# Order of VectorE's and TensorE's work around the rounding of y in a fused decoder layer

## The diff under test

Four things move. (1) On VectorE, in turns with a coming chunk, the small sums of its statistics (`joined`) come after the maxima of y (`k_scale_y`) instead of before. (2) Unit 0's scan, four instructions, is split in two and the rounding of y (`k_round_y`) stands between the halves. (3) On TensorE, `k_down` starts its eight first products when the first copy of the transposed y is there, instead of waiting for both. (4) In `ending`, the last chunk's rounded layer norm (`k_round`, `k_quantized`) comes before chunk k's store, maxima and last Hadamard products, the last chunk's four butterfly stages of tile 1 all come before the maxima of its tile 0, and chunk k's second store comes behind both. In the turn with no chunk ahead, one product of the cross attention stands behind `f_spread`.

```diff
--- before.py
+++ after.py
@@ -786,7 +786,7 @@
                         group(ps[:], [(xqT[:, c, i * P:i * P + P], wx[:, c, 512 * f:512 * f + 512]) for c in range(KC)]
                               ).then_inc(done, 1)
 
-            def k_hadamard(n, i):
+            def k_hadamard(n, i, parts=range(3)):
 
                 def turned(j):
                     if j % 2 == 0:
@@ -807,14 +807,17 @@
                         last = mm(ps[:, a * P:a * P + P], hT[:, j % 2, a * P:a * P + P], had, start=True, stop=True)
                     last.then_inc(done, 1)
 
-                turned(0)
-                turned(1)
-                product(0)
-                turned(2)
-                product(1)
-                turned(3)
-                product(2)
-                product(3)
+                if 0 in parts:
+                    turned(0)
+                    turned(1)
+                    product(0)
+                if 1 in parts:
+                    turned(2)
+                    product(1)
+                if 2 in parts:
+                    turned(3)
+                    product(2)
+                    product(3)
 
             def k_y_turned(n, i):
                 pe.wait_ge(s["qb_done"], CT * n + i + 1)
@@ -829,12 +832,13 @@
 
             def k_down(n, i):
                 wd = wf[:, 2, :].rearrange("p (f o) -> p f o", f=NF)
-                for k in range(2):
-                    pe.wait_ge(*read_out("back", n, "yT", i, k))
                 job = use("back", n, "dn", i)
                 pe.wait_ge(job.freed, job.before)
-                ps, done = job.bank, job.full
-                group(ps[:], [(qT[:, f, :], wd[:, f, :]) for f in range(NF)]).then_inc(done, 1)
+                for f in range(NF):
+                    if f % (NF // 2) == 0:
+                        pe.wait_ge(*read_out("back", n, "yT", i, f // (NF // 2)))
+                    last = mm(job.bank[:], qT[:, f, :], wd[:, f, :], start=(f == 0), stop=(f == NF - 1))
+                last.then_inc(job.full, 1)
 
             def ending(k, n):
                 k_quantized(k)
@@ -858,8 +862,9 @@
                 k_y_turned(k, 0)
                 k_attend(n, 1, range(4, 8))
                 k_down(k, 0)
-                k_hadamard(k, 1)
+                k_hadamard(k, 1, range(0, 2))
                 k_quantized(n)
+                k_hadamard(k, 1, range(2, 3))
                 k_gate_up(n, 0, range(0, 4))
                 k_gate_up(n, 1, range(0, 4))
                 k_y_turned(k, 1)
@@ -936,9 +941,11 @@
                 if quantize_now:
                     fold_values(7)
                 if cross_now:
-                    k_attend(k, 1, range(4, 8))
+                    k_attend(k, 1, range(4, 7 if cross_last else 8))
                 if scan:
                     f_spread(n)
+                if cross_last:
+                    k_attend(k, 1, range(7, 8))
                 if quantize_now:
                     fold_scores(7)
                 if ahead:
@@ -1268,9 +1278,11 @@
                 k_y_turned(k, 0)
                 deviation(n, sk, "b", 2, 1)
                 normalised(n, sk, "b", 2, 1, xs[:, h, :, :], xn2)
-                k_hadamard(k, 1)
+                k_hadamard(k, 1, range(0, 1))
                 k_round(n)
+                k_hadamard(k, 1, range(1, 2))
                 k_quantized(n)
+                k_hadamard(k, 1, range(2, 3))
                 k_silu(n, 0, range(0, 2))
                 k_round_y(k, 1)
                 k_silu(n, 0, range(2, 4))
@@ -1516,10 +1528,13 @@
                 ve.wait_ge(s[f"aggr_{side}"], 5 * (per * n + k) + 4)
                 v.scalar_tensor_tensor(var, csum, 1.0 / D, mdif, ALU.mult, ALU.add).then_inc(q, 1)
 
-            def stats(n, chunk):
+            def x_moments(chunk):
                 b, h = chunk
                 ve.wait_ge(s[f"x_in{h}"], 16 * b + 16)
                 moments(sf, "f", xin[h], range(CT))
+
+            def stats(n, chunk):
+                x_moments(chunk)
                 joined(n, sf, "f", 1, 0)
 
             def scale_shift(n, t, side, per, k):
@@ -1588,9 +1603,13 @@
                                        tmp.rearrange("p a t -> p (a t)"), 1.0, ps[:], ALU.add, ALU.mult
                                        ).then_inc(free, 1)
 
-            def f_states(n, b, h, u):
+            def f_states(n, b, h, u, rows=range(4)):
+                f_first(n, b, h, u)
+                f_rows(n, u, rows)
+
+            def f_first(n, b, h, u):
                 decay = use("front", n, "decay")
-                m, S = u // 4, state[u % 2]
+                S = state[u % 2]
                 if u == 0:
                     ve.wait_ge(s["mixed_k"], 2 * n + 2)
                     ve.wait_ge(s["mixed"], 8 * n + 8)
@@ -1612,9 +1631,15 @@
                     v.tensor_reduce(S[:, :, 0], carry[:, u, :].unsqueeze(2), AX.X, ALU.add).then_inc(s["s0_set"], 1)
                 ve.wait_ge(s["kv_ready"], 8 * n + u + 1)
                 ve.wait_ge(s["s0_set"], 8 * n + u + 1)
-                for vv in range(4):
+
+            def f_rows(n, u, rows):
+                decay = use("front", n, "decay")
+                m, S = u // 4, state[u % 2]
+                for vv in rows:
                     last = v.tensor_tensor_scan(S[:, vv, 1:C + 1], decay.bank[:, C * m:C * m + C], vrep(n, u)[:, vv, :],
                                                 S[:, vv, 0:1], ALU.mult, ALU.add)
+                if rows[-1] < 3:
+                    return
                 if u < 7:
                     last.then_inc(s["scanned"], 1)
                 else:
@@ -1802,20 +1827,19 @@
                 joined(n, sk, "b", 2, 1)
                 scale_shift(n, sk, "b", 2, 1)
                 k_scales(n)
+                k_round(n)
                 k_out(k, hk, 0)
                 k_scale_y(k, 1)
-                k_round(n)
                 k_gated(n, 0, range(0, 2))
                 k_round_y(k, 1)
                 k_gated(n, 0, range(2, 4))
                 for stage in range(4):
                     k_butterfly(n, 0, stage)
                     k_gated(n, 1, range(stage, stage + 1))
-                k_out(k, hk, 1)
-                for stage in range(3):
+                for stage in range(4):
                     k_butterfly(n, 1, stage)
                 k_scale_y(n, 0)
-                k_butterfly(n, 1, 3)
+                k_out(k, hk, 1)
                 k_round_y(n, 0)
                 k_scale_y(n, 1)
                 k_round_y(n, 1)
@@ -1961,16 +1985,19 @@
                     last_quantized(0)
                     last_quantized(1)
                 elif coming:
-                    stats(number(coming), coming)
+                    x_moments(coming)
                 if fold_now:
                     clamped(0, 0, 4096)
                 if back:
                     k_scale_y(k, 1)
-                if ahead:
-                    f_states(p, *ahead, 0)
+                if coming and not quantize_now:
+                    joined(number(coming), sf, "f", 1, 0)
+                if ahead:
+                    f_states(p, *ahead, 0, range(0, 2))
                 if back:
                     k_round_y(k, 1)
                 if ahead:
+                    f_rows(p, 0, range(2, 4))
                     f_bonus(p)
                     f_outputs(p, ahead[1], 0)
                 if ahead:
```

## The computation

```python
def bitlinear(x, w):                       # act_quant: 8 bits per token by its absmax; weight_quant: ternary
    return einsum('bsh,oh->bso', act_quant(x), weight_quant(w))
def h_bitlinear(x, w):                     # fwht: normalised Walsh-Hadamard transform over 2048
    return einsum('bsh,oh->bso', act_quant(fwht(x)), weight_quant(w))
def ffn(x, w_gate, w_up, w_down):
    return h_bitlinear(silu(bitlinear(x, w_gate)) * bitlinear(x, w_up), w_down)

# x: (4, 512, 512); attn is a recurrence over tokens: S = S * decay + k v, o = r (S + bonus k v)
x = x + attn(layernorm(x))                 # 32 heads, decays from the data, group norm, gate
x = x + cross_attention(layernorm(x), ctx_512)   # 16 heads over 64 context tokens
x = x + ffn(layernorm(x))
```

## Where the time went without the edit

| | before |
|---|---|
| median of 3 runs | 1162.28 us (1160.05 to 1162.68) |
| the profiled execution | 1160.59 us, span 1158.8 us |
| TensorE (PE) busy | 1046.3 us, 90% |
| VectorE (DVE) busy | 885.1 us, 76% |
| ScalarE (ACT) busy | 573.0 us, 49% |
| GpSimd (POOL) busy | 316.4 us, 27% |
| chain that ended last | PE 55%, DVE 22%, issue 9%, ACT 6%, DMA 5% |

### Its profile

How to read it: one execution, slowest core, us unless ns; L and a number is a source line. 1 busy time by engine, 2 the same in 40 slices (tenths; PEclk the granted TensorE clock), 3 DMA queues, 4 the chain that set the end, 5 groups by cost and what they waited for, 6 DMA issues and landing times.

```text
span 1158.8 us, 15401 instructions
## 1 busy us (share of the span) xinstructions
PE 1046.3 (90%) x5048; PEld 628.8 (54%) x5078; DVE 885.1 (76%) x1503; ACT 573.0 (49%) x1262; POOL 316.4 (27%) x212
## 2 busy tenths in 40 slices
PE   6968988499999999899999999999999999889785
PEld 4546546344674467545763467447744676345444
DVE  3338957997798788787898779877897878756674
ACT  3352457345554456354645464455544564466444
POOL 0015322442215312352045213522154124401000
PEclk9879998799999999999999999999999999989898
DMA  9975977442016300532035202620162006212000
GB/s 338 412 256 156 283 267 294 99 119 74 20 35 166 109 19 20 130 92 91 12 81 145 91 1 55 182 73 19 26 175 104 6 19 149 100 43 73 1 19 19
DMA packets 64147, 126.64 MB, mean 109 GB/s; under 512 B 6336, under 2 KB 39360, under 8 KB 60096
## 3 DMA queue, kind: packets, MB, share of 16 engines
q1 hardware_dynamic: 62048, 110.92, 31.3%
q10 hardware_dynamic: 2016, 14.68, 3.7%
HBM read 71.05 MB, written 20.97 MB: 79 GB/s over the span
## 4 chain that ended last, share of the span: by engine, by line
PE 55%; DVE 22%; issue 9%; ACT 6%; DMA 5%; POOL 2%; SPq 1%; DVEq 0%; ACTq 0%; POOLq 0%
PE bank L499 32%; PE bank L761 4%; DVE work L1616 4%; PE bank L807 3%; PE bank L622 3%; DVE work L1744 3%; DMA work<-in_ffn 2%; PE bank L682 2%; PE bank L513 2%; DVE work L1743 2%; POOL work L2028 1%; DVE st L1753 1%; DVE work L1727 1%; PE bank L798 1%; DVE work L1544 1%
## 5 line engine op out<-in xcount | busy, mean ns | idle before, releaser
L499 PE MATMUL bank<-work,wp 128*128 128x256 f32 (+2 forms) x960 | 225.9, 390 | 4.6 <-DVE work L1544 2.6
L499 PEld LDWEIGHTS bank<-work,wp 128*128 128x128 f32 (+2 forms) x960 | 174.2, 185 | 48.8 <-issue 16.4
L499 PE MATMUL bank<-wf,work 128*128 128x512 bf16 x738 | 169.6, 382 | 14.3 <-issue 7.1
L2005 POOL TENSOR_TENSOR work<-work 128x512 f32<-128x512 f32 x64 | 70.5, 1122 | 388.0 <-DVE work L1571 388.0
L2014 POOL TENSOR_TENSOR work<-work 128x1024 f32<-128x1024 f32 x60 | 144.5, 2412 | 109.4 <-DMA work<-work 109.4
L1616 DVE TENSOR_TENSOR_SCAN work<-bank,work 128x256 f32<-128x256 f32 x240 | 160.6, 733 | 8.1 <-POOL work L2014 1.8
L499 PEld LDWEIGHTS bank<-wf,work 128*128 128x128 bf16 x768 | 72.6, 98 | 106.1 <-issue 9.6
L761 PE MATMUL bank<-gv,work 128*128 128x512 f32 x256 | 119.2, 604 | 2.6 <-ACT work L1189 2.1
L499 PE MATMUL bank<-gv,work 128*128 128x512 f32 x256 | 117.3, 602 | 0.2
L1177 ACT ACTIVATE work<-bank,st 128x64 f32<-128x64 f32 x256 | 76.2, 323 | 70.2 <-DVE st L1677 69.9
L1744 DVE TENSOR_TENSOR work<-work 128x1024 f32<-128x1024 f32 (+1 forms) x80 | 82.1, 1026 | 0.0
(11 more groups left out here) (162 smaller groups left out, 1548.9 us busy)
## 6 DMA issues: line engine op xcount, KB each, us to landing
work<-work SPq DMA_DIRECT2D x240, 128.0 KB, 2.5
gv<-g_scratch SPq DMA_DIRECT2D x16, 1024.0 KB, 5.7
gv<-v_scratch ACTq DMA_DIRECT2D x14, 1024.0 KB, 5.0
wf<-in_pairs SPq DMA_DIRECT2D x7, 1792.0 KB, 8.6
v_scratch<-wf SPq DMA_DIRECT2D x64, 128.0 KB, 6.6
g_scratch<-gv SPq DMA_DIRECT2D x8, 1024.0 KB, 8.6
xin<-in_x SPq DMA_DIRECT2D x8, 512.0 KB, 3.5
work<-in_ffn SPq DMA_DIRECT2D x1, 4096.0 KB, 27.0
```

The source lines that it names most:

```text
L499: last = mm(dst, l, r, start=(n == 0), stop=(n == len(pairs_) - 1), **kw)
L2005: g.tensor_tensor(a, a, xT[:, 2 * j:2 * j + 2, 1:C + 1], ALU.add).then_inc(s["mixed"], 1)
```

## On the chip

Run time went down by 1.6%.

| | before | after |
|---|---|---|
| median | 1161.87 us (1160.05 to 1162.68, 4 runs) | 1143.74 us (1141.01 to 1144.58, 4 runs) |
| ratio | | 0.9842, 95% interval 0.9821 to 0.9863 |
| profiled span | 1158.8 us | 1139.2 us |
| PE / DVE / ACT busy | 1046.3 / 885.1 / 573.0 us | 1039.7 / 875.1 / 572.3 us |

The account below looks back on a forecast made before the run. It took PE to be on the chain through the rest of the steady turn, held up only by its waits for y; 8 (steady turns) + 4.5 (ending) + 1.5 (down) = 14 us less, so 1148 us, range 1139 to 1156.

Parts of the forecast that it names:

- y would come 2.5 us earlier: Steady turns: sums behind the maxima and rounding after two scan pieces bring y of the second tile about 2.5 us earlier.
- PE could take back only its wait: Steady turns: PE regains only what it waited for y; such waits sum to 8.7 us in 5 cases, 8 counted.
- The stretched small sum: Steady turn, L1513: a tiny sum of the next statistics took 2.32 us beside a GpSimd product, making y's rounding late.
- The count of turns: Steady turns: six turns, most of six times 1.4 us regained by PE, counted as 8 us.
- The layer norm moved forward in the ending: Ending: last chunk's rounded LN ready near 1089, two products still in front, gate work starts about 4.5 us earlier.
- The butterflies and the late store: Ending: four butterflies before tile 0's maxima cost 1.3 us more; L1775's store no longer stops DVE, which waited 1.39 us.
- Down from the first copy: Down starting with the first copy saves 1 us of a wait like L499's 1.63 us, once or twice: 1.5 us.
- The forecast for the ending, 6.0 us: Ending: net about 4.5 us from layer norm, butterflies and store, plus 1.5 us from down starting with the first copy.
- The strongest counter-case: Rounding inside unit 0's scan delays scans that bind the following turn, six times 1.2 to 2 us: about 1168; slower 0.03.

## Looking back

### Why the prediction was right, and which of its steps missed

**The main cause: in five steady turns PE waited 1.5 to 1.9 us for y of the older chunk's second tile, and the change takes that wait away.** (y is what the Hadamard products give; it is rounded by ScalarE and then VectorE, and PE transposes the result.) I forecast 1148 us, 1139 to 1156, faster; it came out at 1143.74 us against 1161.87, 18.1 us less. Of this the five turns are 1.9 us each (122.3 us a turn before, 120.4 after), some 9.5 us. Either of the two moves in VectorE's order does more than half of it alone. With only the small sums of the next chunk's statistics moved behind the maxima of y, the ratio is 0.9949 [0.9931, 0.9966], 5.9 us less, and a turn 121.0 us. With only the rounding moved into the scan it is 0.9960 [0.9945, 0.9976], 4.6 us less, and a turn 121.3 us. They feed one wait, through two engines in turn. With the sums alone ScalarE rounds early and VectorE comes late from its scan (wait left: 0.45 us); with the rounding alone VectorE is on the spot and ScalarE is late (0.75 us). With both nothing is left. The forecast that y would come 2.5 us earlier and that PE could take back only its wait was right: counted from the transposes of tile 0, VectorE's rounding starts 17.2 us later and not 19.8.

**The stretched small sum is real; I had read it from one turn.** A sum over 128x2 elements took 2.32 us because it started at 586.30, just behind a GpSimd product that started at 586.24 and ended at 588.60, as the sum did. It took 2.32 us in all five turns. Moved behind the maxima it starts when no GpSimd product runs and takes 0.15 us. Elsewhere in the kernel before, a sum of the same line and size took 1.23 us: it started at 279.59, beside GpSimd products that ended at 280.80. Three of the four maxima of y, which are reduces, now overlap with the GpSimd product, and they keep their 0.69 us. The Trainium skill, "SBUF — State Buffer", section "Who interferes with whom", says that a tensor_tensor with both inputs in SBUF contends with GpSimd's reads, that the one that issues first holds the shared port pair, and that tensor_reduce never contends on this chip. The traces agree in both: 2.32 us against 0.15 us, and 0.69 us unchanged.

**The count of turns was wrong, and its size too low.** I took six turns at about 1.4 us, 8 in all. It is five at 1.9. The sixth turn has no coming chunk, hence no sums, and it never waited; it is 118.6 us before and after. Its rows in the kernel before, free of the wait, were a control that could have been read in advance:

```profile
958.39 2.09 ACT L1242 ACTIVATE work<-work,wp,st 128x2048 f32<-128x2048 f32 x1 [1.64 <-DVE st L1760]
...
962.86 1.06 PE L826 MATMUL bank<-identb,work 128*128 128x128 bf16 x16
```

ScalarE stands idle 1.64 us before the rounding here, not the 3.45 us of the turns with sums, just as in these turns of the kernel after. From the transposes of tile 0 to those of tile 1 this turn takes 19.2 us, as every turn of the kernel after; the five before it take 20.9 to 21.3 us.

**The layer norm moved forward in the ending: 4.5 us forecast, by a path that failed.** The last chunk's rounded layer norm was to be ready early, near 1089 us, and the gate work to start 4.5 us earlier. The norm is ready at that point, but the gate work starts only 3.2 us earlier, and 2.2 us with this move alone. The forecast left out that the norm now stands ahead of chunk k's store on VectorE, and that PE waits for this store: 3.30 us, before 0.91 us. It also had no term for the clock. Before, PE stood idle for 3.39 and 1.52 us ahead of the gate work, and its first 5 us were granted 0.70; without these waits they are granted 1.00 (all three profiles with the new order; 0.64 to 0.76 in the five with the old one). That gives 1.2 us in the kernel after, and so ScalarE's rounding of chunk k's tile 1 comes 4.5 us earlier after all. With the move alone it comes 3.6 us earlier and the time is 2.8 us less (0.9976 [0.9956, 0.9995]); the difference is that eight Hadamard products ran at a lower granted clock in one profile (2.08 us) than in the other (1.16 us), behind the same wait of 2.68 us.

**The butterflies and the late store: this step of the sum failed.** I set 1.3 us lost against 1.39 us of a wait removed, and called it even. With only these two put back into the kernel after, the ending is 121.1 us long and not 123.2: they cost 2.1 us, 1.5 us of it up to the rounding of the last chunk's tile 0. The price of a butterfly stage ahead of the maxima was too low: its four instructions take 2.42 us by the rows. And the wait it saves was counted twice, here and with down: VectorE waited 1.39 us for a down's result, and starting down from the first copy, alone, leaves 0.52 us of that (with the layer norm moved alone it is still 1.40 us). With the other edits in, the wait saved is 0.53 us. The time could not show this difference (0.9851 [0.9815, 0.9888] against 0.9842 [0.9821, 0.9863]); only the traces do, one for each kernel.

**Down from the first copy: 1.5 us forecast, 1.8 us in the trace.** Alone it gives 0.9981 [0.9956, 1.0006], which is not clear of zero. In the steady turns it gives nothing (122.3 us with it), as other products stand between the transposes and down.

**The forecast for the ending, 6.0 us, came near the measured 5.6 us in part by luck.** The layer norm and down alone gave 3.6 and 1.8 us, and the butterflies took 2.1 us back: 3.3 us. Most of the rest came from the clock. With the butterflies and the store as before, the ending is 7.7 us shorter, not 5.4; 0.9 us of the difference are the eight products above, and 1.2 us are the Hadamard products of the last chunk's tile 1, 7.0 us at a granted clock of 0.78 against 8.2 us at 0.66 with the layer norm moved alone, behind the same 6.80 us of idle PE.

**Left out of the sum: the product behind the spread.** It brings the spread forward by 0.9 us. The kernel after is 2.1 us shorter there, but 1.2 us of that are 16 products at a granted clock of 0.80 instead of 0.70, and one run without this edit, with PE idle for the same 4.53 us as before, had the 0.80 too. Alone the edit gave 1.0004 [0.9987, 1.0021].

**The strongest counter-case did not occur.** I feared that the rounding inside the scan would delay the scan and bind the next turn, for 1168 us. The rounding found ScalarE's part done within 0.19 us even in the worse case, and moving 1.2 us of work in front of two scan pieces did not lengthen the turn: the run with it alone has 121.3 us where the kernel before has 122.3. The work itself stood on VectorE before as well, right behind the same scan.

### What to carry to other kernels

Where a late engine holds up a busy one, follow the wait back through every engine that hands the data on: two partial cures of the same wait do not add, and each shows the next limit. A tiny VectorE tensor_tensor on two SBUF inputs cost 2.32 us here instead of 0.15 when it started behind a GpSimd product, so let a reduce, which kept its time, run beside such a product instead. And price each part of a bundle against the state that the other parts leave: the wait that a reorder was to save may be gone already, and what moves ahead of a store delays whoever waits for that store.

### What the runs showed that was not expected

- In every one of the eight profiles PE stood idle for 2.2 to 3.0 us ahead of L725, the transposes that open the cross attention, in the second of the five turns ("issue": nothing in the profile releases it), and this turn was 2.3 to 4.3 us longer than its neighbours. What holds PE there, perhaps the turn of the hardware loop, is open. Comparing whole spans puts this, and the first 270 us (269.6 to 273.3 us over the profiles), into the change's account.
- The granted clock of one stretch differed between kernels that are the same there and had waited the same: 0.70 and 0.80 behind 4.53 us of idle PE, 10.08 and 8.84 us for 16 products; and 2.08 and 1.16 us for eight products behind 2.68 us. A short wait of a steady turn can cost it too: behind 1.88 us of idle PE, 16 products of the fourth turn took 5.36 us in two profiles and 3.67 us in two others.
